# Attention scores issued one pair of heads ahead, with the norms, the output projection and the rounding of the parts moved to match

## The edit

On TensorE the scores of pair p+1 are issued where those of pair p were; the first pair is issued around the first two `shifted`. The transposes of the normed rows and the half of the output projection that needs only the first two groups of heads (`attn_out(0)`) now stand ahead of the transposes of the maxima. On VectorE all of the router's norm, and in layer 2 the statistics of the second norm, stand ahead of the first score; the turns of the head groups stand one or two scores later, and the logits are read ahead of the maxima's chain. ScalarE rounds the high parts behind the second exponential instead of the first, and the middle parts behind the fourth instead of the third; in layer 2 the router's rows are turned and copied earlier (pairs 3 and 4 instead of 6 and 7). GpSimd subtracts the parts ahead of the additions of the bias and of the base. No arithmetic is added or left out.

```diff
--- before.py
+++ after.py
@@ -690,6 +690,16 @@
                 if lr is not None:
                     k = routed(lr, y.n)
                     rstd(1, v_lnr, 5 * k + 5)
+                if lp == 2:
+                    rstd(0, v_lnp, nln(lp, z.n) + 11)
+                if la is not None:
+                    pool.wait_ge(a_split, 2 * q.n + 1)
+                    nc.gpsimd.tensor_tensor(QKFLAT, QKFLAT, QKP[0], ALU.subtract).then_inc(g_split, 1)
+                if la == 0 and not (isinstance(t.n, int) and t.n < 0):
+                    maxima_mask()
+                if la is not None:
+                    pool.wait_ge(a_split, 2 * q.n + 2)
+                    nc.gpsimd.tensor_tensor(QKP[2], QKFLAT, QKP[1], ALU.subtract).then_inc(g_split, 1)
                 if lp == 0:
                     add_output_bias(z, lp)
                 if la in (1, 2):
@@ -698,16 +708,6 @@
                     pool.wait_ge(v_res, t.n)
                     xv = Xall[:, bass.ts(y.batch(2), TT), :]
                     nc.gpsimd.tensor_tensor(xv, xv, UALL[:, bass.ts(y.batch(2), TT), :], ALU.add).then_inc(g_base, 1)
-                if la is not None:
-                    pool.wait_ge(a_split, 2 * q.n + 1)
-                    nc.gpsimd.tensor_tensor(QKFLAT, QKFLAT, QKP[0], ALU.subtract).then_inc(g_split, 1)
-                if la == 0 and not (isinstance(t.n, int) and t.n < 0):
-                    maxima_mask()
-                if la is not None:
-                    pool.wait_ge(a_split, 2 * q.n + 2)
-                    nc.gpsimd.tensor_tensor(QKP[2], QKFLAT, QKP[1], ALU.subtract).then_inc(g_split, 1)
-                if lp == 2:
-                    rstd(0, v_lnp, nln(lp, z.n) + 11)
                 if la == 0:
                     wait(pool, p_st, 8 * (q.n - 1))
                     alone(pool)
@@ -869,11 +869,11 @@
                         wait(act, p_pv, QUADS * t.n + pr // 2 - 1)
                         nc.scalar.activation(PT[pr % 4].rearrange("p h a t -> p (h a t)"),
                                              PTT[pr % 2][:, :, :].rearrange("p h k -> p (h k)"), ACT.Exp).then_inc(a_exp, 1)
-                        if pr == 0 and la is not None:
+                        if pr == 1 and la is not None:
                             high_parts()
-                        if pr == 2 and la is not None:
+                        if pr == 3 and la is not None:
                             middle_parts()
-                        if lr is not None and pr == (3 if lr == 0 else 7):
+                        if lr is not None and pr == (3 if lr == 0 else 4):
                             router_input(routed(lr, t.n - 1), lr)
                 elif lr is not None:
                     router_input(routed(lr, t.n - 1), lr)
@@ -1151,6 +1151,12 @@
                             norm_apply(st, 0, UALL[:, bass.ts(z.batch(lp), TT), :], prepared_rows, a, prepared, None)
                             normed_rows = lambda a: UALL[:, z.batch(lp) * TT + a, :]
 
+                def read_logits():
+
+                    dve.wait_ge(p_log, k + 1)
+                    nc.vector.tensor_copy(LOG[:, bass.ts(y.batch(lr), TT), :],
+                                          PM[:, 0:TT * NE].rearrange("p (a e) -> p a e", a=TT)).then_inc(v_log, 1)
+
                 def score(hp, a):
 
                     if ls is None:
@@ -1174,47 +1180,42 @@
 
                 if t.phase and t.n == NB - 1:
                     expert_out_0(NE - 1, (2, 3))
-                score(0, 0)
                 if lr is not None:
                     kept = XN[b % 2]
                     wait(dve, (s_rows1 if lr == 0 else s_rows2)[b % 2], 16 * (b // 2))
-                    norm_apply(rn, 1, kept, routed_rows, 0, powers, v_xr)
-                score(0, 1)
-                if lr is not None:
-                    norm_apply(rn, 1, kept, routed_rows, 1, powers, v_xr)
-                score(1, 0)
-                if lc is not None:
-                    turn_group(0)
-                score(1, 1)
-                score(2, 0)
-                score(2, 1)
-                score(3, 0)
-                if lc is not None:
-                    turn_group(1)
-                score(3, 1)
-                if lc is not None:
-                    h = Steps(dve, v_ot, HEAD_STEPS * t.n + 2)
-                    invert(h)
-                score(4, 0)
-                if lc is not None:
-                    scale(h)
+                    for a in range(TT):
+                        norm_apply(rn, 1, kept, routed_rows, a, powers, v_xr)
                 if lp == 2:
                     rows = normed_rows
                     st = Steps(dve, v_lnp, nln(lp, z.n) + 6)
                     st.settle()
-                    norm_stats(st, 0, rows, 0)
+                    for a in range(TT):
+                        norm_stats(st, 0, rows, a)
+                    norm_spread(st, 0)
+                score(0, 0)
+                score(0, 1)
+                score(1, 0)
+                score(1, 1)
+                score(2, 0)
+                if lc is not None:
+                    turn_group(0)
+                score(2, 1)
+                score(3, 0)
+                score(3, 1)
+                score(4, 0)
+                if lc is not None:
+                    turn_group(1)
+                    h = Steps(dve, v_ot, HEAD_STEPS * t.n + 2)
+                    invert(h)
+                    scale(h)
                 score(4, 1)
                 if lc is not None:
                     turn_back(h, t, 0)
-                if lp == 2:
-                    norm_stats(st, 0, rows, 1)
                 score(5, 0)
+                score(5, 1)
+                score(6, 0)
                 if lc is not None:
                     turn_group(2)
-                if lp == 2:
-                    norm_spread(st, 0)
-                score(5, 1)
-                score(6, 0)
                 if lp == 2:
                     dve.wait_ge(p_a, 4 * (z.n - 1) + 1)
                     norm_apply(st, 0, XNS, rows, 0, powers + 1, v_xn)
@@ -1224,12 +1225,12 @@
                 score(7, 0)
                 if lc is not None:
                     turn_group(3)
+                if lr is not None and ls is not None:
+                    read_logits()
                 score(7, 1)
+                if lr is not None and ls is None:
+                    read_logits()
                 negmax_and_last_heads()
-                if lr is not None:
-                    dve.wait_ge(p_log, k + 1)
-                    nc.vector.tensor_copy(LOG[:, bass.ts(y.batch(lr), TT), :],
-                                          PM[:, 0:TT * NE].rearrange("p (a e) -> p a e", a=TT)).then_inc(v_log, 1)
                 if la is not None:
                     dve.wait_ge(p_a, 4 * q.n + 4)
                     wait(dve, p_pv, QUADS * (q.n - 1))
@@ -1539,6 +1540,29 @@
                 z, q, y = t.next(3), t.next(2), t.next(-1)
                 before = t.done(2) + 16 * t.done(1)
                 projected = None if la is None else 3 * q.n
+                if la is not None:
+                    if isinstance(q.n, int) and q.n % NB == 0 and q.n < 2 * NB:
+                        pe.wait_ge(s_w[la], 80)
+                    pe.wait_ge(v_xn, q.n + 1)
+
+                    wait(pe, v_bank, before if isinstance(q.n, int) and q.n % NB == 0 and q.n < 2 * NB else before - 1)
+                    wait(pe, a_bank, projected)
+                    alone(pe)
+                    for ct in range(CT):
+                        for a in range(TT):
+                            ins = nc.tensor.transpose(PS[0][:, ct * T + a * P:ct * T + (a + 1) * P], XNS[:, a, ct * P:(ct + 1) * P], ident)
+                    ins.then_inc(p_a, 1)
+                def attn_out(i):
+
+                    pe.wait_ge(v_ot, HEAD_STEPS * (t.n - 1) + 5 * (i + 1))
+                    for a in range(TT):
+                        ins = mm(PM[:, a * C:(a + 1) * C], OT[:, i, a * P:(a + 1) * P], WO[lo % 2][:, i, :],
+                                 start=(i == 0 and a == 0), stop=(i == PAIRS - 1), skip_group_check=True)
+                    return ins
+
+                if lo is not None:
+                    wait(pe, v_log, routed_before(t))
+                    attn_out(0)
                 if lc is not None:
                     pe.wait_ge(v_nm, 6 * (t.n + 1))
                     alone(pe)
@@ -1546,46 +1570,31 @@
                         ins = nc.tensor.transpose(nm_bf[:, a * P:(a + 1) * P],
                                                   NMP[:, a, :, :].rearrange("p i h -> p (i h)"), identb)
                     ins.then_inc(p_nm, 1)
-                if la is not None:
-                    if isinstance(q.n, int) and q.n % NB == 0 and q.n < 2 * NB:
-                        pe.wait_ge(s_w[la], 80)
-                    pe.wait_ge(v_xn, q.n + 1)
-
-                    wait(pe, v_bank, before if isinstance(q.n, int) and q.n % NB == 0 and q.n < 2 * NB else before - 1)
-                    wait(pe, a_bank, projected)
```

(57 more changed lines are left out.)

## What the kernel has to compute

```python
def _L0_xattn_ref(query, key, value, mask, Wq, bq, Wk, bk, Wv, bv, Wo, bo):
    ...
    scores = jnp.einsum('bhqd,bhkd->bhqk', q, k) / jnp.sqrt(jnp.float32(hd))
    scores = jnp.where(mask, scores, jnp.float32(-jnp.inf))
    attn = jax.nn.softmax(scores, axis=-1)
    ctx = jnp.einsum('bhqk,bhkd->bhqd', attn, v)
    ctx = ctx.transpose(0, 2, 1, 3).reshape(B, S, H * hd)
    return ctx @ Wo + bo
...
x = x + _L0_xattn_ref(_layernorm(x, axis=-1), ctx_1024, ctx_1024, mask_Bx1xSxS2_bf1, ...)
x = x + _L0_ffn_ref(_layernorm(x, axis=-1), ...)
x = x + _L1_xattn_ref(_layernorm(x, axis=-1), ctx_1024, ctx_1024, ..., L1_xattn_time_decay)
x = x + _L1_ffn_ref(_layernorm(x, axis=-1), ...)   # layer norm, self-attention, layer norm, experts
```

## Where the time went without the edit

| what | value |
|---|---|
| median of 3 runs | 1261.94 us (1261.63 to 1263.83) |
| profiled execution, its own time | 1263.43 us |
| its span | 1261.2 us, 18537 instructions |
| TensorE matmul (PE) busy | 1081.6 us, 86% |
| TensorE weight load (PEld) busy | 731.2 us, 58% |
| VectorE (DVE) busy | 606.8 us, 48% |
| ScalarE (ACT) busy | 416.8 us, 33% |
| GpSimd (POOL) busy | 404.6 us, 32% |
| chain that ended last | PE 66%, DVE 18%, issue 7%, ACT 3%, DMA 3%, POOL 1% |
| mean granted TensorE clock | 0.942 |

### Profiler output for the unedited kernel

One profiled execution on the slowest core, in us unless ns is written; L12 is line 12 of the kernel. 1 busy time (PEld: TensorE's weight loads), 2 busy tenths in 40 slices (PEclk: granted clock), 3 DMA queues, 4 the chain that ended last, 5 costly groups with the idle time before them and its releaser, 6 DMA issues.

```text
span 1261.2 us, 18537 instructions
## 1 busy us (share of the span) xinstructions
PE 1081.6 (86%) x6594; PEld 731.2 (58%) x6616; DVE 606.8 (48%) x2176; ACT 416.8 (33%) x576; POOL 404.6 (32%) x352
## 2 busy tenths in 40 slices
PE   3689998846999999989999999888888279999995
PEld 3355555423666688846666666555654136666665
DVE  4577887654000001277777776788875711111111
ACT  2154433322222211424443344554454032222220
POOL 5244432005044444432111222333220151344433
PEclk9699999876999999979999999999998589999998
DMA  6834454242144433363444332334444031433421
GB/s 178 194 90 117 130 133 124 91 137 68 46 136 155 143 125 105 111 174 86 110 105 107 86 78 76 77 119 129 124 111 151 25 100 61 148 127 119 133 82 39
DMA packets 94640, 140.29 MB, mean 111 GB/s; under 512 B 17560, under 2 KB 74719, under 8 KB 94548
## 3 DMA queue, kind: packets, MB, share of 16 engines
q1 hardware_dynamic: 85332, 114.52, 31.9%
q0 software_dynamic: 9216, 24.58, 6.2%
HBM read 103.41 MB, written 35.66 MB: 110 GB/s over the span
## 4 chain that ended last, share of the span: by engine, by line
PE 66%; DVE 18%; issue 7%; ACT 3%; DMA 3%; POOL 1%; SPq 1%; POOLq 0%; DVEq 0%; ACTq 0%
PE PTT L1676 18%; PE PS L1691 8%; PE PO L1533 7%; PE PS L1474 6%; DVE JUNK L1169 5%; PE PTT L1518 4%; PE PM L1691 4%; PE PO L1691 4%; PE PS L1497 3%; PE PM L1566 3%; DVE MX L1164 2%; DVE YALL L1047 2%; ACT XINT L870 2%; PE PS L1482 2%; PE PTT L1523 2%
## 5 line engine op out<-in xcount | busy, mean ns | idle before, releaser
L870 ACT ACTIVATE XINT<-PTT 128x1024 f32<-128x1024 f32 x192 | 192.2, 1025 | 113.3 <-PE PTT L1518 78.1
L1676 PE MATMUL PTT<-YALL,WREG 128*128 128x512 f32 (+1 forms) x576 | 225.8, 551 | 3.7 <-issue 2.9
L1497 PE MATMUL PS<-STK 96*128 96x256 bf16 x768 | 143.1, 287 | 51.9 <-DVE MX L1169 26.7
L1676 PEld LDWEIGHTS PTT<-YALL,WREG 128*128 128x128 f32 x576 | 110.3, 192 | 110.8 <-issue 106.9
L649 POOL TENSOR_TENSOR RSTD<-VE,POWH 128x2 f32<-128x2 f32 x48 | 34.4, 716 | 388.3 <-DVE VE L1010 388.0
L1518 PE MATMUL PTT<-STK 99*128 99x256 bf16 (+1 forms) x768 | 137.4, 276 | 21.4 <-ACT XINT L870 11.6
L1497 PEld LDWEIGHTS PS<-STK 96*128 96x128 bf16 x768 | 56.4, 99 | 136.2 <-DVE MX L1169 60.7
L1691 PE MATMUL PS<-WREG,STK 128*128 128x256 f32 x512 | 113.0, 379 | 0.0
L1169 DVE CUSTOM_DVE_ANT_0 JUNK<-PS,XINT 128x256 bf16<-128x256 f32 x256 | 94.5, 418 | 33.0 <-PE PS L1497 31.6
L1169 DVE CUSTOM_DVE_ANT_0 JUNK<-PS,YALL 128x256 bf16<-128x256 f32 x256 | 94.0, 418 | 30.1 <-issue 21.2
L1691 PEld LDWEIGHTS PS<-WREG,STK 128*128 128x128 f32 x512 | 97.3, 190 | 18.3 <-issue 5.7
(11 more groups left out here) (195 smaller groups left out, 1614.2 us busy)
## 6 DMA issues: line engine op xcount, KB each, us to landing
WREG<-in_w SPq DMA_DIRECT2D x32, 1024.0 KB, 6.1
query_key_parts<-QKP SPq DMA_DIRECT2D x24, 768.0 KB, 3.7
STK<-query_key_parts SPq DMA_DIRECT2D x96, 192.0 KB, 3.5
STK<-query_key_parts SPq DMA_DIRECT2D x96, 128.0 KB, 3.5
STK<-query_key_parts SPq DMA_DIRECT2D x96, 64.0 KB, 3.7
YALL<-in_ctxT SPq DMA_DIRECT2D x16, 256.0 KB, 4.5
WQKV<-in_wqkv SPq DMA_DIRECT2D x3, 768.0 KB, 5.4
Xall<-in_x SPq DMA_DIRECT2D x8, 256.0 KB, 6.7
```

The lines of the kernel that those rows point to most:

```text
L870: nc.scalar.activation(PT[pr % 4].rearrange("p h a t -> p (h a t)"), PTT[pr % 2][:, :, :].rearrange("p h k -> p (h k)"), ACT.Exp).then_inc ...
L1497: ins = mm(bk[:, h * T:(h + 1) * T], QS[q.par][0:KSTK, 2 * hp + h, a * P:(a + 1) * P], KS[q.par][0:KSTK, 2 * hp + h, :], start=True, stop= ...
L1676: ins = mm(PTT[k % 4 // 2][:, k % 2, 0:cols.stop - cols.start], W1[par][:, c, f * P:(f + 1) * P], ZT[par][:, c, cols], start=(c == 0), sto ...
```

## On the chip

Slower: a run takes 0.59% more time than it did.

The changed kernel takes 1271.62 us, the median of 20 runs (1261.65 to 1279.31); the kernel before, run beside it, takes 1264.18 us (1260.89 to 1267.83, 20 runs). The ratio is 1.0059, with a 95% interval of 1.0043 to 1.0076: the change makes the kernel slower by 0.6%, where 1242 us had been forecast. The changed kernel also scatters more: 17.7 us between its fastest and slowest run, 6.9 us before; the fastest had a mean granted TensorE clock of 0.940, the slowest 0.925. Its profiled execution took 1274.11 us, with a span of 1271.9 us.

A forecast was written before the change was run, and what follows sets the result against it. The prediction took TensorE to bound the attention rounds, with only its idle time removable: 12 (maxima) + 6 (exponentials) + 14 (banks) - 12 (early router work) = 20 us gained, so 1242 us, range 1224 to 1262.

The forecast's parts named there:

- Of the bank waits I expect a third back, 14 us, as the head turns are better spread: TensorE's waits for VectorE to empty a score bank, roughly 44 us in 24 rounds: 14 us back.
- The wait ahead of the maxima's transposes: TensorE's 14.3 us over 15 rounds behind small VectorE steps nearly vanishes, as other work fills the gap: 12 us back.
- The waits for an exponential: TensorE's 11.6 us between 480 and 1010 us: with the rounding one place later, 6 us back.
- The charge of 12 us for the router's norm ahead of the first score: Layers 0 and 2, 16 rounds: early VectorE work, in layer 2 stalling TensorE at the second pair, costs 12 us.
- The forecast's rival for a slower end, 1276 us: Early VectorE work holds TensorE 2 us in each of 16 rounds, bank waits do not shrink: 14 us more; slower 0.14.

## Review

### Why the prediction was wrong

The main cause of the slowdown is the order that the change gave VectorE in the middle of a round: the turn of the second head group, the inversion and the scaling now stand in a row, with no read of a score between them, so that a score bank stays full and TensorE waits for it. In layer 0, where the scaling at the end of this row also met an addition on GpSimd, the wait was longest, and twice the granted clock fell to half behind it. With only these steps spread again the changed kernel took 1246.7 us, 25 us less than the 1271.6 us of the change and 1.5% less than the kernel before it (ratio 0.9853, 0.9830 to 0.9875). With only these steps put in a row in the kernel before, it became slower by 1.1% (1275.7 against 1263.3 us, ratio 1.0112, 1.0084 to 1.0140).

- "Of the bank waits I expect a third back, 14 us, as the head turns are better spread": this is the step that failed. The diff was misread: the turn of the second group moved two scores later and the inversion one, down to the scaling, which stayed, so that steps that were separated by scores stand together. TensorE's waits for a score bank in the whole kernel rose from 41.3 to 55.3 us instead of falling by 14; with the steps spread they were 35.8 us.
- The second step that failed is one that the forecast put at nothing without a reason, the clock. In the changed kernel a wait of 1.41 us in layer 0 was followed by some 10 us at half clock, twice, and the two rounds took 31.1 us instead of 26.9: 8.4 us together. In the whole profiled execution TensorE's busy time rose by 16.5 us in all with the same matmuls, while its idle time fell by 5.8 us: the waits that shrank outweigh those that grew, and the slower clock turns that gain into a loss. Falls of the clock are not new: the kernel before has three of 3.4 us in layers 1 and 2, each behind a wait of 0.8 to 1.1 us. The wait of 1.41 us was this long because GpSimd's addition of the bias, moved as well, met VectorE's scaling (1.25 instead of 0.42 us). With the addition put back alone, no round of layer 0 took 31 us, and that layer became 11 us shorter; but in layer 2 the addition then met the router's norm, TensorE waited 2.65 us in four rounds, in each of which the clock fell, and the kernel took 1274.4 us, no less. That the wait brings the clock down is argued from the order of the two and from the rounds of layer 0 in which the wait was about 0.6 us, in none of the first six of which the clock fell; no experiment changed the wait alone, and why it fell in two rounds with the long wait and not in three stays open.
- The wait ahead of the maxima's transposes: 12 us back was forecast, and it fell from 14.3 to 2.3 us. The size is right; no run tries the mechanism, the work put into the gap, by itself. What the forecast did not count is the wait for the load of these maxima, which rose from 7.5 to 12.7 us in the whole kernel and takes 5 us of the gain back.
- The waits for an exponential: 6 us back was forecast, and they fell from 11.6 to 2.3 us between about 480 and 1020 us. The reason given, that the rounding is one exponential later, was wrong, and the gain is luck so far: with the head steps spread, the rounding early or late gave 1244.9 and 1246.7 us in separate comparisons with overlapping ratios (0.9849 to 0.9882, 0.9830 to 0.9875), and waits for an exponential of 6.6 and 5.8 us between 480 and 1010 us. The scores that run ahead, between the shifted matmuls, may be what gives the exponentials time; this is not shown.
- The charge of 12 us for the router's norm ahead of the first score was too high. In four rounds of layer 2 TensorE waits 0.77 to 0.83 us for the first bank, at the second pair as forecast, and in the first and last of the six from round 16 on 0.1 us; in layer 0 there is no such wait over 0.1 us. That is 3.4 us. One of the four, in the changed kernel:

```profile
845.02 0.39 PE L1498 MATMUL PS<-STK 96*128 96x256 bf16 x2 [0.77 <-DVE MX L1170]
```

- The forecast's rival for a slower end, 1276 us, lies near the measured time, but by another way: of its two conditions, 2 us of this wait in each of 16 rounds did not happen (only with the bias addition put back did the wait reach 2.65 us, in four rounds), and the other, that the bank waits do not shrink, did.
- Not foreseen: from round 22 on the changed kernel loses 8.7 us. SyncE's queue still issues the loads of the parts when the maxima are ready, so their load leaves at 939.07 us, 1.0 us after the end of their copy (0.1 us before the change). TensorE's matmul behind it starts 4.5 us after that issue (3.2 us before), having waited 4.72 us (2.00 before), and the clock is at half until 950 us. The round takes 26.9 us instead of 21.6. The load and the wait before the change:

```profile
936.20 0.73 SPq L509 DMA_DIRECT2D STK<-NMT  x1
...
939.35 1.05 PE L1518 MATMUL PTT<-STK 99*128 99x256 bf16 x8 [2.00 <-DMA STK<-NMT]
```

and after it:

```profile
939.07 0.73 SPq L509 DMA_DIRECT2D STK<-NMT  x1
...
943.56 1.04 PE L1519 MATMUL PTT<-STK 99*128 99x256 bf16 x4 [4.72 <-DMA STK<-NMT]
```

The sum of the forecast was a gain of 20 us. Without the row of head steps the change brings 17.7 us (1264.4 to 1246.7), near the forecast but not by its terms: there the bank waits fell by 5.5 us and not by 14, the early router work cost far less than 12 us, and the wait for the load of the maxima rose by 11 us, which the forecast did not have. One unnoticed ordering on VectorE outweighed all of it. Which part of the rest of the change brings the gain is not shown.

### What to carry to other kernels

Where an engine empties the banks of another, count the steps that stand in a row between two of its reads, in the new order of the code, not only the work that is moved: here 0.7 us more in a row, in each round, cost over 1%. An instruction moved on GpSimd changes which of VectorE's instructions it meets, so such a move is to be tried in every layer in which the code runs. And a wait of a microsecond may cost much more than itself when the granted clock falls behind it. More scatter between the runs was a sign of it here: the changed kernel's fastest and slowest run differ in their mean granted clock, 0.940 and 0.925.

### What the runs showed of the hardware that was not expected

- A VectorE scaling of two SBUF inputs (128x256, float32) took 1.23 to 1.25 us instead of 0.42 when it began 0.3 us behind the start of a GpSimd addition of 1.27 us; two normalizing steps with one tensor input (subtract the mean, multiply) took 2.55 us together instead of 0.73 us while GpSimd made two such additions. The Trainium skill, in "SBUF — State Buffer", section "SBUF: two separate sides", calls the pair of ports that the two engines share an exclusive lock and not a split of bandwidth. The scaling that ends 0.29 us after the addition agrees in the main; but 0.29 us is less than the 0.42 us of a whole scaling, so the trace does not show it blocked to the end of the addition.
- After a TensorE wait of 1.41 us the granted clock fell from 1.00 to 0.50, 0.7 us after the end of the wait, inside a round that was otherwise dense, and stayed there for 10 us. It fell in two of five rounds of that shape, and in all four rounds with a wait of 2.65 us.
- The changed kernel's 20 runs lie between 1261.65 and 1279.31 us; with the head steps spread the five runs lie within 2.4 us.
